# An attention and feed-forward kernel: three score banks at the hand-over, the feed-forward from step 64, and input scales for four tiles in one pass

### What is the reference?

```python
h = layernorm(x)
q = rmsnorm((h @ Wq) per head, gq);  k = rmsnorm((ctx @ Wk) per head, gk);  v = ctx @ Wv
x = x + softmax(q k^T / sqrt(128)) v @ Wo
h = layernorm(x)
def bit_linear(x, w):      # 8-bit rows of x, ternary w
    s = 127 / max(max|x| of the row, 1e-5)
    t = 1 / max(mean|w|, 1e-5)
    return (clip(round(x*s), -128, 127) / s) @ (clip(round(w*t), -1, 1) / t)
h = silu(bit_linear(h, w_gate)) * bit_linear(h, w_up)
h = rmsnorm(h, ln_weight)
return x + bit_linear(h, w_down)
```

### What does the change do?

The last three score tiles get a bank each (`QB`, the lower half of `KQ`, and `SB`), and the exponentials of tiles 61, 62 and 63 are issued in steps 64, 65 and 66, one step ahead of before. The feed-forward's step 0 moves from step 65 to step 64. Variances are finished in three parts (4, 9 and 3 tiles), and their sum with epsilon and the product with the mean move from VectorE to GpSimd. `fx` has eight slots; from tile 4 on, maximum, clamp, reciprocal and factors are one operation each for four tiles, in steps 4, 8 and 12. Some buffers move, and the loop over steps 8 to 15 is written out.

```diff
-FFN_AT = NT + AT_X - AT_GU - 1
+FFN_AT = NT
+LN_PARTS = (slice(0, 4), slice(4, 13), slice(13, B))
+VAR_AT = (NT - 2, NT, FFN_AT + 7)
+FROOT_AT = (NT - 1, NT + 1, FFN_AT + 8)
+CENTERED = (0, 2, 10)
+FX_AT = {0: (0,), 1: (1,), 2: (2, 4), 3: (3, 5), 4: (6, 7), **{n: (n + 3,) for n in range(5, 13)}}
...
+        def S_of(t):
+            return {NT - 3: QB, NT - 2: KQ[:, 0:GW]}.get(t, SB)
...
-            with eng.Fori(2, B // G) as b:
-                for g in range(G):
-                    ffn(b, g)
-            straight(ffn, B, B + AT_FO)
+            straight(ffn, 2 * G, B + AT_FO)
...
+        def clamp_tiles(n):
+            return (n, n + 1) if n < G else (n, n + G) if n % G == 0 else (n, n)
...
             def ffn_roots(i):
+                pool.tensor_scalar(fvar[:, c], mv[:, c, 1], LN_EPS, None, ALU.add).then_inc(f_ve, 1)
+                pool.tensor_scalar(fnm[:, c], mv[:, c, 0], -1.0, None, ALU.mult).then_inc(f_ng, 1)
                 pool.tensor_tensor(fvar[:, c], fvar[:, c], negh[:, c], ALU.pow).then_inc(f_rs, 1)
+                pool.tensor_tensor(fnm[:, c], fnm[:, c], fvar[:, c], ALU.mult).then_inc(f_nm, 1)
...
             def drain(b, g):                                   # ScalarE
-                exponentials(b, g)
+                if now(b, g) <= NT:
+                    exponentials(b, g)
                 q_pieces(b, g)
                 k_squares(b, g)
                 o_high(b, g)
+                if now(b, g) in range(NT, NT + AT_X - 1):
+                    exponentials_of(now(b, g) + 1 - AT_X)
...
-                if live(b, g, 0, B):                           # VectorE, feed-forward
-                    dve.tensor_reduce(xam[:, r, :], fx[:, s, :], axis=AX_X, op=ALU.max,
+                lo, hi = clamp_tiles(now(b, g))
+                if lo < min(hi, B):
+                    n, r, r8 = hi - lo, lo % SLOTS, lo % (2 * SLOTS)
+                    dve.wait_ge(f_fx, max(FX_ORDER.index(t) for t in range(lo, hi)) + 1)
+                    dve.tensor_reduce(xam[:, r:r + n, 0], fx[:, r8:r8 + n, :], axis=AX_X, op=ALU.max,
                                       apply_absolute_value=True).then_inc(f_xm, 1)
...
+                    dve.reciprocal(xsc[:, r8:r8 + n, :], xcl[:, r:r + n, :]).then_inc(f_sx, 1)
...
-                    need(te, exp_ok, b, g, AT_S, 1)            # TensorE, scores
+                    t = now(b, g) - AT_S
+                    if t == NT - 2:
+                        te.wait_ge(klo_ok, NT - 1)
+                    elif t == NT - 1:
+                        te.wait_ge(exp_ok, NT - 3)
+                    elif t != NT - 3:
+                        need(te, exp_ok, b, g, AT_S, 1)
```

More of the change, by code:

```diff
@@ L47 @@
 AT_T, AT_GU, AT_HT, AT_DN, AT_FO = 1, 2, 5, 6, 7
-FFN_AT = NT + AT_X - AT_GU - 1
+FFN_AT = NT
 F_CHUNKS = 12
 FW = 3 * KT * FF // F_CHUNKS
-PREP_AT = NT - 2
-ROOTS_ON, CENTER_ON = 1, 2
-LN_FIRST = (PREP_AT - AT_E - 1) // G
+LN_PARTS = (slice(0, 4), slice(4, 13), slice(13, B))
[3 more added lines that the diff above has]
+FX_AT = {0: (0,), 1: (1,), 2: (2, 4), 3: (3, 5), 4: (6, 7), **{n: (n + 3,) for n in range(5, 13)}}
+FX_ORDER = [t for n in range(13) for t in FX_AT[n]]
 XB = 4
@@ L173, in first @@
         def first(b):
-            return isinstance(b, int) and b < 2
+            return isinstance(b, int) and (b < 2 or b >= NT // G)
+        def S_of(t):
+            return {NT - 3: QB, NT - 2: KQ[:, 0:GW]}.get(t, SB)
         def kss_of(b, s):
@@ L268, in build_program @@
         fbuf = wqs[:, :, :, :].rearrange("p a k n -> p (a k n)").bitcast(F32)
-        fx, fxr, fo = (fbuf[:, i * 2 * DM:(i + 1) * 2 * DM].rearrange("p (s n) -> p s n", s=2)
-                       for i in range(3))
+        fxr, fo = (fbuf[:, i * 2 * DM:(i + 1) * 2 * DM].rearrange("p (s n) -> p s n", s=2)
+                   for i in (1, 2))
+        fx = work[:, 0:8 * DM].rearrange("p (s n) -> p s n", s=8)
         fxT = fbuf[:, 7 * DM:8 * DM].bitcast(F16).rearrange("p (s k n) -> p s k n", s=2, k=KT)
@@ L273, in build_program @@
         fnm = sb("fnm", [P, B])
-        xam, xcl, xsc, hss, hva, hrr, ham, hcl, hin, hfa, hcd = (
-            sb(n, [P, SLOTS, 1]) for n in ("xam", "xcl", "xsc", "hss", "hva", "hrr", "ham", "hcl",
+        xam, xcl, hss, hva, hrr, ham, hcl, hin, hfa, hcd = (
+            sb(n, [P, SLOTS, 1]) for n in ("xam", "xcl", "hss", "hva", "hrr", "ham", "hcl",
                                            "hin", "hfa", "hcd"))
-        xcg = sb("xcg", [P, SLOTS, 2])
+        xcg = sb("xcg", [P, 2 * SLOTS, 2])
+        xsc = sb("xsc8", [P, 2 * SLOTS, 1])
         def slots(ap, n):
             return ap.rearrange("p (s n) -> p s n", s=n)
-        hh = slots(work[:, 0:2 * FF], 2)
-        sil = (stage[:, 4 * FF:5 * FF], work[:, 2 * FF:3 * FF])
-        hqT = work[:, 3 * FF:4 * FF].bitcast(F16).rearrange("p (s j n) -> p s j n", s=2, j=FJ)
+        hh = slots(wvo[:, 4 * FF:6 * FF], 2)
+        sil = (stage[:, 4 * FF:5 * FF], wvo[:, 2 * FF:3 * FF])
+        hqT = wvo[:, 3 * FF:4 * FF].bitcast(F16).rearrange("p (s j n) -> p s j n", s=2, j=FJ)
         hw = slots(stage[:, 0:2 * FF], 2)
@@ L297, in build_program @@
         f_va = sem("f_va")
+        f_ve = sem("f_ve")
+        f_ng = sem("f_ng")
         f_rs = sem("f_rs")
@@ L359, in now, with clamped @@
             return G * b + g if isinstance(b, int) else -1
+        def clamped(t):
+            return t + 1 if t < G else G + t // G
+        def clamp_tiles(n):
+            return (n, n + 1) if n < G else (n, n + G) if n % G == 0 else (n, n)
         def batch(b, g, off):
@@ L422, in build_program @@
         W_SPLIT, CT_SPLIT = 9, 12
-        ln_parts = (slice(0, LN_FIRST), slice(LN_FIRST, B))
         @block.sync
@@ L511, in ffn_roots, with ffn_roots_at @@
             def ffn_roots(i):
-                c = ln_parts[i]
+                c = LN_PARTS[i]
                 pool.wait_ge(f_va, i + 1)
+                pool.tensor_scalar(fvar[:, c], mv[:, c, 1], LN_EPS, None, ALU.add).then_inc(f_ve, 1)
+                pool.tensor_scalar(fnm[:, c], mv[:, c, 0], -1.0, None, ALU.mult).then_inc(f_ng, 1)
+                pool.wait_ge(f_ve, i + 1)
                 pool.tensor_tensor(fvar[:, c], fvar[:, c], negh[:, c], ALU.pow).then_inc(f_rs, 1)
-            def ffn_roots_first(b, g):
-                if now(b, g) == PREP_AT + ROOTS_ON:
-                    ffn_roots(0)
+                pool.wait_ge(f_rs, i + 1)
+                pool.wait_ge(f_ng, i + 1)
+                pool.tensor_tensor(fnm[:, c], fnm[:, c], fvar[:, c], ALU.mult).then_inc(f_nm, 1)
+            def ffn_roots_at(n):
+                if n in FROOT_AT:
+                    ffn_roots(FROOT_AT.index(n))
             def roots_at(b, g):
@@ L552, in kq_roots @@
                     need(pool, exp_ok, b, g, 0, 5)
-                    pool.tensor_tensor(rkq[:, g % 4, :], kqe[:, g % 2, :], negh[:, 0:2 * HG],
+                    lo = HG if now(b, g) == NT else 0
+                    pool.tensor_tensor(rkq[:, g % 4, lo:], kqe[:, g % 2, lo:], negh[:, lo:2 * HG],
                                        ALU.pow).then_inc(root_ok, 1)
@@ L594, in drain @@
                 p_low(b, g)
-                ffn_roots_first(b, g)
+                ffn_roots_at(now(b, g))
             def ffn(b, g):
@@ L614, in ffn @@
                                        ALU.pow).then_inc(f_rr, 1)
-                if live(b, g, 0, B):
[L616 to L620, removed]
+                lo, hi = clamp_tiles(now(b, g))
+                if lo < min(hi, B):
+                    n, r, r8 = hi - lo, lo % SLOTS, lo % (2 * SLOTS)
+                    pool.wait_ge(f_xc, clamped(lo))
+                    if hi > 2 * SLOTS:
+                        pool.wait_ge(f_hh, hi - 2 * SLOTS)
+                    pool.tensor_tensor(xcg[:, r8:r8 + n, :],
+                                       wm127[:, 0:2].rearrange("p (a n) -> p a n", a=1).to_broadcast([P, n, 2]),
+                                       xcl[:, r:r + n, :].to_broadcast([P, n, 2]), ALU.mult).then_inc(f_cg, 1)
                 if live(b, g, 4, B):
@@ L625, in ffn @@
                     pool.tensor_tensor(hcd[:, r, :], hcl[:, r, :], wm127[:, 2:3], ALU.mult).then_inc(f_cd, 1)
-                if now(b, g) == G + 2:
-                    ffn_roots(1)
+                if FFN_AT + now(b, g) >= NT + AT_E + 1:
+                    ffn_roots_at(FFN_AT + now(b, g))
             steps(pool, fill, early, step, drain, ffn)
@@ L724, in exponentials, with exponentials_of @@
                     ins.then_inc(exp_ok, 1)
+            def exponentials_of(t):
+                s = t % 2
+                act.wait_ge(nb_ok, t + 1)
+                act.wait_ge(pn_ok, t - 1)
+                act.wait_ge(root_ok, t + 2)
+                for h in range(HG):
+                    c = slice(h * SKV, (h + 1) * SKV)
+                    ins = act.activation(pe[:, s, c], S_of(t)[:, c], ACT.Exp,
+                                         scale=rkq[:, (t + 1) % 4, HG + h:HG + h + 1],
```

(112 more changed lines are left out.)

### Where does the old version spend its time?

One profiled execution on the slowest core, in us unless ns is written; L12 is line 12 of the kernel. 1 busy time (PEld: TensorE's weight loads), 2 busy tenths in 40 slices (PEclk: granted clock), 3 DMA queues, 4 the chain that ended last, 5 costly groups with the idle time before them and its releaser, 6 DMA issues.

```text
span 459.4 us, 14672 instructions
## 1 busy us (share of the span) xinstructions
PE 399.0 (87%) x4462; PEld 311.7 (68%) x4462; DVE 423.5 (92%) x1245; ACT 421.8 (92%) x1460; POOL 386.8 (84%) x360
## 2 busy tenths in 40 slices
PE   0447976899999999999999999999999679788885
PEld 0336755588788878878788787888887546555553
DVE  3889999799999999999999999999999868999995
ACT  3688999899999999999999999999999589899972
POOL 2127676699999999999999999999999967888882
PEclk9998999899999999999999999999999999999999
DMA  8941853347445444444544544554666531000011
GB/s 291 429 193 25 294 96 71 70 94 160 100 105 115 110 98 112 112 107 101 113 109 97 114 113 93 115 114 92 116 107 103 116 70 24 11 25 34 23 36 58
DMA packets 140238, 50.18 MB, mean 109 GB/s; under 512 B 135856, under 2 KB 137904, under 8 KB 139312
## 3 DMA queue, kind: packets, MB, share of 16 engines
q1 hardware_dynamic: 139920, 48.78, 42.8%
q10 hardware_dynamic: 288, 1.05, 0.6%
HBM read 14.16 MB, written 2.10 MB: 35 GB/s over the span
## 4 chain that ended last, share of the span: by engine, by line
PE 53%; DVE 17%; POOL 13%; issue 11%; ACT 3%; DMA 2%; POOLq 0%; DVEq 0%; SPq 0%; ACTq 0%
PE KQ L386 17%; PE EB L386 14%; PE SO L386 14%; PE TK L386 4%; POOL rkq L553 3%; POOL phl L565 2%; POOL stage L607 2%; DVE ham L1242 2%; POOL work L543 2%; DMA stage<-in_wqP 2%; PE TM L1388 2%; POOL qshl L530 2%; POOL hrr L613 1%; DVE work L897 1%; DVE wqs L956 1%
## 5 line engine op out<-in xcount | busy, mean ns | idle before, releaser
L553 POOL TENSOR_TENSOR rkq<-kqe,negh 128x8 f32<-128x8 f32 x65 | 107.0, 1646 | 13.4 <-DVE kqe L1085 13.2
L721 ACT ACTIVATE work<-SO,nbias,rkq 128x128 f32<-128x128 f32 x256 | 111.7, 527 | 0.8 <-DVE kqe L1085 0.6
L386 PE MATMUL KQ<-hT,wqs 128*128 (+1 forms) x1536 | 101.9, 224 | 11.6 <-DVE qhl L1076 8.4
L386 PEld LDWEIGHTS KQ<-hT,wqs 128*128 128x128 f16 x1536 | 93.9, 100 | 18.4 <-issue 13.8
L386 PE MATMUL EB<-As,wvo 128*128 128x256 f16 x768 | 95.4, 274 | 0.2 <-issue 0.2
L530 POOL TENSOR_TENSOR qshl<-work,qshl 128x512 f16<-128x512 f32 x64 | 74.5, 1165 | 19.9 <-ACT work L745 19.9
L386 PEld LDWEIGHTS EB<-As,wvo 128*128 128x128 f16 x768 | 75.6, 99 | 23.0 <-issue 0.8
L565 POOL TENSOR_TENSOR phl<-work,phl 128x512 f16<-128x512 f32 x64 | 74.1, 1158 | 5.6 <-DVE phl L1155 5.4
L543 POOL TENSOR_TENSOR work<-work,rinv 128x512 f32<-128x512 f32 x64 | 66.6, 1040 | 4.1 <-DVE rinv L1042 4.1
L721 ACT ACTIVATION_READ_ACCUMULATOR work<-SO,nbias,rkq 128x1 f32 x256 | 62.1, 245 | 0.0
L386 PEld LDWEIGHTS SO<-kT,qhl 128*128 128x128 f16 x768 | 47.2, 97 | 18.3 <-issue 12.0
(11 more groups left out here) (158 smaller groups left out, 908.9 us busy)
## 6 DMA issues: line engine op xcount, KB each, us to landing
xs<-in_xP SPq DMA_DIRECT2D x4, 512.0 KB, 21.2
stage<-in_wqP SPq DMA_DIRECT2D x4, 512.0 KB, 10.8
wvo<-in_woP SPq DMA_DIRECT2D x1, 2048.0 KB, 18.1
out<-wqs SPq DMA_DIRECT2D x16, 128.0 KB, 1.7
raw<-in_ctxT ACTq DMA_DIRECT2D x1, 1024.0 KB, 6.5
wvo<-in_wvP SPq DMA_DIRECT2D x1, 1024.0 KB, 13.7
raw<-in_ctxP SPq DMA_DIRECT2D x1, 1024.0 KB, 20.0
kT<-khl SPq DMA_TRANSPOSE x64, 2.7
```

Source lines behind the costliest of these rows:

```text
L386: last = matmul(out, lhsT=left(i), rhs=right(j), start=start and n == 0, stop=stop and n == 2)
L553: pool.tensor_tensor(rkq[:, g % 4, :], kqe[:, g % 2, :], negh[:, 0:2 * HG], ALU.pow).then_inc(root_ok, 1)
L721: ins = act.activation(pe[:, s, c], SB[:, c], ACT.Exp, scale=rkq[:, (g - AT_X + 1) % 4, HG + h:HG + h + 1], bias=nbias[:, s, h:h + 1], acc ...
```

### How long did it take before?

| what | value |
|---|---|
| time, median of 3 (lowest, highest) | 459.97 us (459.86, 460.95) |
| time of the profiled execution | 461.22 us |
| its span | 459.4 us |
| VectorE busy | 423.5 us (92%) |
| ScalarE busy | 421.8 us (92%) |
| TensorE busy | 399.0 us (87%) |
| GpSimd busy | 386.8 us (84%) |

### What happened to the run time?

New time over old: 1.0075, so slower.

| what | before | changed |
|---|---|---|
| time, median of 16 | 461.0 us (459.86 to 463.82) | 465.32 us (461.73 to 467.26) |
| ratio to before | 1 | 1.0075 (95%: 1.0054 to 1.0096) |
| profiled execution, its span | 461.22 us, 459.4 us | 465.15 us, 463.2 us |

The ratio comes from all executions of both kernels; it is not the quotient of the two medians, which would be 1.0094. The prediction's sum started from 460.0 us, the median of three; the median of 16 is 461.0.

The account below looks back on a forecast made before the run. Bounds: step order and one score bank in the hand-over, VectorE with ScalarE close behind in the steady feed-forward. 460.0 - 2.4 (batch) - 3.0 (earlier start) - 0.6 (variances) = 454.0 us, range 450.5 to 458.3.

Parts of the forecast that it names:

- The start one step earlier is worth 3 us of idle time: Hand-over from attention to feed-forward: moved work is paid by VectorE's idle 3.1 and 1.7 us, counted as 3 us gained.
- The batch gives 2.4 us: Steady feed-forward: one pass over four tiles costs VectorE 0.38 us a tile, not 0.71; 0.2 taken for twelve tiles.
- ScalarE's share: Steady feed-forward: ScalarE, busy 9.65 of 10 us, lets only 0.15 to 0.28 of VectorE's 0.33 us a tile count.
- The variances give 0.6 us: Just before the feed-forward: splitting the power shortens GpSimd's 2.43 us; moved sums and products cost about as much; 0.6 gained.
- The way to slower: Full GpSimd, doubled exponentials in step 64 and the long four-tile maximum delay products: 462 us; chance of slower 0.06.

### Why was the prediction wrong?

Predicted were 454.0 us (450.5 to 458.3), faster by 6 us; the change made the kernel slower, 1.0075 of before. Below, a "product" without an engine is VectorE's product of a feed-forward tile, one for each of 16 tiles, and its times count from the mark, the start of the q square of attention step 61 on GpSimd in the same trace.

**The main cause of the slower time** is the start of the feed-forward one step earlier under two waits of TensorE that the change left where they stood: at the top of feed-forward step 5 for the last low part of attention's output, at the top of step 6 for the last residual. With the start at step 64 the work that they wait for stands in the attention part of the same step (69 and 70), where it had been done a step earlier, so TensorE's fourth gate product waited 3.2 us and started 0.22 us after the last low part ended. That it waited for the semaphore and not for its own inputs is read from the program, and borne out by moving the wait, after which the 3.2 us were gone. With these waits alone moved down to the instructions whose banks they guard, the kernel took 1.0015 of before in place of 1.0075, a gain of 0.6% (about 2.8 us; the two ratios' intervals together give it an uncertainty of some 0.35%, and the two were timed on different occasions, each against the kernel before). With the start alone put back at step 65 it took 1.0020. Which of the two waits counts for more was not tried apart. In two of the three traced kernels with the start at 64 and the waits at the top, the clock granted to TensorE fell after the wait (four gate products of 1.86 and 1.87 us in place of 1.03) and VectorE, which sets the pace there, then stood idle for them; in the traced execution of the changed kernel it did not fall, and moving the waits there saved only 0.8 us: the fourth gate product started 3.3 us sooner, but VectorE was busy 4.86 of 5 us there and its own fourth product came at 47.06 us either way. The mean clocks of whole executions point the same way. Without those below 0.975 (the two traced ones among these had a clock of 0.79 in the first 40 us, far from the change), the mean is 0.9835 to 0.984 in the three kernels with the start at 64 and the waits at the top (12, 6 and 8 executions), and 0.988 to 0.990 in the four with the waits moved or the start at 65. That the clock makes up the difference between 0.8 and 2.8 us is argued from this, not isolated by a run.

**"The start one step earlier is worth 3 us of idle time"** is the step that failed. It took idle time of VectorE as time to be filled, and never asked what the first product of the feed-forward waits for. It counted 3.0 us of gain; with the start alone put back the kernel took 1.0020 in place of 1.0075, so the earlier start cost about 0.5%. Against the same kernel with the start at 65 the first product came 1.7 us sooner (31.66 against 33.38 us), against the kernel before 1.0 us. It follows the last exponentials on ScalarE, then one scaling and two layer norms, then a table load of 1.28 us and the first Silu, and none of these moved by a step. The Trainium skill (ScalarE: Activation LUTs, What ACT_TABLE_LOAD costs) gives 1283 ns for such a load; the trace agrees with 1.28 us. That gain was lost again by the third product (42.65 us against 41.13 before): the sums of the last softmax tile now stood behind the first product on VectorE, so that GpSimd waited 3.69 us for them and VectorE 1.15 us for GpSimd. Moving the sums ahead of it brought the third product to 41.43 us, but the time only to 1.0057, as TensorE's wait still came (3.06 us in that trace). With the sums moved and the two waits of TensorE moved as well the kernel took 0.9993 of before (0.9968 to 1.0019): the loss is gone, and a gain is still not there.

**"The batch gives 2.4 us"** (0.2 us for each of twelve tiles) was wrong in size. The sum of durations, 0.71 us for a tile against 0.38 in a batch, was right as a sum, but not as a time. From the clamp of `h` to the next product, VectorE's stretch with these operations in it, it is 1.83 us before, 1.48 in a step without a batch and 2.57 in a step with one; the mean of three and one is 1.75, so 0.08 us a tile are won in that stretch, and not the 0.33 of the durations or the 0.2 of the forecast; from product to product it is less still. Four steps with a batch take 17.86 us from product to product (423.12 to 440.98 us), 17.99 before and 17.82 in the changed kernel with the batches undone. The clamp and the reciprocal of one tile had stood in the gaps in which VectorE waits for its own previous results; take them out and the gaps stay. These are rows of the kernel before:

```profile
426.74 0.20 DVE L1257 TENSOR_SCALAR hcl<-ham,hrr 128x1 f32<-128x1 f32 x1
...
426.87 0.40 DVE L1262 TENSOR_REDUCE xam<-wqs 128x1 f32<-128x256 f32 x1
427.30 0.15 DVE L1270 TENSOR_SCALAR xcl<-xam 128x1 f32<-128x1 f32 x1
427.38 0.15 DVE L1274 RECIPROCAL hin<-hcl 128x1 f32<-128x1 f32 x1
...
427.56 0.21 DVE L1278 TENSOR_SCALAR hfa<-hin,hrr 128x1 f32<-128x1 f32 x1
427.69 0.15 DVE L1284 RECIPROCAL xsc<-xcl 128x1 f32<-128x1 f32 x1
...
427.90 0.75 DVE L1289 TENSOR_SCALAR stage<-stage,hfa 128x1024 f32<-128x1024 f32 x1
```

and of a step without a batch in the changed kernel, where `hin`, `hfa` and `stage` still start 0.20 to 0.25 us apart with nothing between them:

```profile
420.28 2.37 POOL L627 TENSOR_TENSOR stage<-wvo,raw 128x1024 f32<-128x1024 f32 x1 [0.45 <-DVE wvo L1341]
...
421.64 0.20 DVE L1300 TENSOR_SCALAR hcl<-ham,hrr 128x1 f32<-128x1 f32 x1
421.87 0.17 DVE L1316 RECIPROCAL hin<-hcl 128x1 f32<-128x1 f32 x1
422.07 0.21 DVE L1320 TENSOR_SCALAR hfa<-hin,hrr 128x1 f32<-128x1 f32 x1
...
422.32 0.87 DVE L1331 TENSOR_SCALAR stage<-stage,hfa 128x1024 f32<-128x1024 f32 x1
422.60 0.65 POOL L630 TENSOR_TENSOR hva<-hss,rmse 128x1 f32<-128x1 f32 x1
```

Part of what was won came back in the last but one of these rows: the rounding product starts earlier, while GpSimd's 2.37 us product still runs, and takes 0.87 us in place of 0.75. ScalarE's share, which the prediction took as the bound, fell to 8.56 of 10 us and was not it.

**"The variances give 0.6 us"** was wrong in sign for the last part. The first set on GpSimd did shrink, from 2.43 us to 1.86 (362.84 to 364.70 us), but the second, of nine tiles, took another 2.68 us there (371.25 to 373.93), so the hand-over holds 4.54 us of it in place of 2.43. No gain is seen: with the start at 65, where this and the banks are what is left around the first product, that product came 0.7 us later than before. How much of that is theirs stays open, as the banks were never undone, and TensorE's clock fell there in that trace (0.75 from 365 to 370 us) and not in the one before. The third set takes 2.0 us (409.94 to 411.94) where the power alone took 0.85; with the batches undone the step that holds it is 5.36 us long in place of 4.45. With batches little of it is seen: that step is 4.42 us long, a light one without the set 4.19.

**The way to slower** that was named, GpSimd and the long maximum holding up the products, is not what happened: undoing the batches moved the ratio by 0.1% only, less than its interval. The waits across engines, in lines that the diff leaves alone, were not looked at.

### What carries over to other kernels?

When a pipeline is started a step earlier against the one it follows, list every wait of the new pipeline that stands for "all of the old one is done", and count how many steps of slack each had; those that had one step have none now, and they belong right ahead of the instruction that needs them, not at the top of a step. On an engine that is full by the profile, small operations that stand between dependent ones can be partly free (here taking 0.71 us of them out made the stretch that held them 0.35 us shorter), so what their removal is worth is read from start to start of the large operations around them, not from the sum of their durations. And idle time can be filled only if what ends it moves too: look first at the chain to the first large operation of the new stage.

### What did the runs show of the hardware?

A VectorE tensor_scalar from SBUF to SBUF (128x1024, fp32) took 0.75 us alone, 0.87 where it overlapped the end of a GpSimd product by 0.33 us, and 1.10 at 413.71 us where it overlapped one by 0.56 us (that one ended at 414.27). GpSimd's 128x1 addition, 0.19 us otherwise, took 0.65 when it was issued during it. The Trainium skill (SBUF — State Buffer, Who interferes with whom) says that a VectorE operation in a two-port mode, which a tensor_scalar can enter, and one of GpSimd exclude each other at a shared pair of ports, and that whichever is issued second waits for the first; the stretched one is the later one in all three cases, which agrees, though each grew by less than the overlap in the records.

TensorE's granted clock fell after the idle 3.06 us in one kernel and 2.6 us in another, and not after 3.2 us in a third. In the hand-over it was 0.72 from 365 to 370 us in the changed kernel, where 12 products of attention took 2.77 us in place of 1.47, while the kernel before kept 1.00 through stretches in which TensorE was less busy (2.54 of 5 us). In all seven traces of kernels with the new banks the clock fell somewhere from 365 to 380 us (to 0.66 to 0.80 in its lowest 5 us), in the one trace of the kernel before it didn't; no run shows what that cost. A count of idle microseconds in one trace did not tell which execution would fall.
